# Two graph layers on eight cores: adjacency blocked on the host and read in 8 KB runs, a whole chunk's loads issued first

## The edit

The host stores each core's adjacency as `adj_b[c, g, h, p, :]`, so that one partition's two row tiles by 1024 columns are 2048 contiguous fp32, 8 KB. `mask` in SBUF becomes `[P, C1, T, TB]`, so that these land as 2 KB runs. A group is one DMA of 256 packets, not two of 512. GpSimd issues the eight groups of the first chunk before it waits for the row maximum, not two. Readers of the mask follow the new order; the buffers that share its memory in layer 1 move, and the diagonal is read by two DMAs.

```diff
-        mask = sb("mask", [P, T, N], F8)
+        mask = sb("mask", [P, C1, T, TB], F8)
+        own = mask[:, 0, :, 0:CW]
...
-        h1f = mask[:, :, CW:2 * CW].bitcast(F32)
-        uw = mask[:, :, 2 * CW:4 * CW].bitcast(BF16)
+        h1f = mask[:, 0, :, CW:2 * CW].bitcast(F32)
+        uw = mask[:, 1, :, :].bitcast(BF16)
...
             def load_mask(n):
                 c, g = divmod(n, G1)
                 if c:
-                    pool.wait_ge(adj_in[g], 32 * c)
-                for k in range(2 * c, 2 * c + 2):
-                    pool.dma_start(mask[:, g * JG1:(g + 1) * JG1, k * CW:(k + 1) * CW],
-                                   adj_v[:, g * JG1:(g + 1) * JG1, k * CW:(k + 1) * CW]).then_inc(adj_in[g], 16)
+                    pool.wait_ge(adj_in[g], 16 * c)
+                pool.dma_start(mask[:, c, g * JG1:(g + 1) * JG1, :].rearrange("p (h t) i -> p h (t i)", h=2),
+                               adj_b[c, g].rearrange("h p i -> p h i")).then_inc(adj_in[g], 16)
...
             pool.wait_ge(x_in[NG - 1], 16)
-            for n in range(2):
+            for n in range(G1):
                 load_mask(n)
             pool.wait_ge(rowmax, 1)
             pool.partition_all_reduce(amax[:, 1:2], amax[:, 0:1], P,
                                       bass.bass_isa.ReduceOp.max).then_inc(allmax, 1)
-            for n in range(2, C1 * G1):
+            for n in range(G1, C1 * G1):
                 load_mask(n)
...
-        in_maps.append({"x": own_first(nodes, core), "adj_t": rolled, **shared})
+        blocked = rolled.reshape(8, 2, 2, 128, 4, 1024).transpose(4, 0, 1, 3, 2, 5).reshape(4, 8, 2, 128, 2048)
+        in_maps.append({"x": own_first(nodes, core), "adj_b": np.ascontiguousarray(blocked), **shared})
```

More of the change, by code:

```diff
@@ L38, in __call__, with graph_layers @@
         self.settle(0)
-def graph_layers(nc, x, adj_t, w0, w0_t, att_src, att_dst, gat_w, gat_w_t, gat_a,
+def graph_layers(nc, x, adj_b, w0, w0_t, att_src, att_dst, gat_w, gat_w_t, gat_a,
                  e_wih_t, e_whh_t, e_bih, e_bhh, n_wih_t, n_whh_t, n_bih, n_bhh, out):
@@ L65, in graph_layers @@
     out_v = out.rearrange("(t p) f -> p t f", p=P)
-    adj_v = adj_t.rearrange("(t p) i -> p t i", p=P)
     h1_d = nc.dram_tensor("h1_d", (N, F), F32).ap().rearrange("(t p) f -> p t f", p=P)
@@ L151, in graph_layers @@
         nrow = est[:, :, :].rearrange("p b i -> p (b i)").bitcast(BF16)[:, 0:H * CW].rearrange("p (h i) -> p h i", h=H)
-        h1f = mask[:, :, CW:2 * CW].bitcast(F32)
-        uw = mask[:, :, 2 * CW:4 * CW].bitcast(BF16)
-        xh = mask[:, :, 4 * CW:4 * CW + H * 2 * F1 * 2].bitcast(F16).rearrange("p t (h s f) -> p t h s f", h=H, s=2)
+        h1f = mask[:, 0, :, CW:2 * CW].bitcast(F32)
+        uw = mask[:, 1, :, :].bitcast(BF16)
+        xh = mask[:, 2:4, :, :].rearrange("p c t i -> p (c t i)")[:, 0:T * H * 2 * F1 * 2].bitcast(F16)\
+            .rearrange("p (t h s f) -> p t h s f", h=H, s=2, f=F1)
         e_all = stats[:, :, 0:H]
@@ L310, in _ @@
             with nc.allow_non_contiguous_dma(reason="a matrix's diagonal has no run"):
-                diag = bass.AP(tensor=adj_t.tensor, offset=0, ap=[[N + 1, P], [P * (N + 1), Q], [1, 1]])
-                sp.dma_start(dn[:, :].unsqueeze(2), diag).then_inc(diag_in, 16)
+                for a in range(2):
+                    diag = bass.AP(tensor=adj_b.tensor, offset=a * (2 * TB * P + 2 * P),
+                                   ap=[[2 * TB + 1, P], [TB + P, 2], [1, 1]])
+                    sp.dma_start(dn[:, 2 * a:2 * a + 2].unsqueeze(2), diag).then_inc(diag_in, 16)
             for c in range(C1):
@@ L378, in _ @@
                                       bass.bass_isa.ReduceOp.max).then_inc(allmax, 1)
-            for n in range(2, C1 * G1):
+            for n in range(G1, C1 * G1):
                 load_mask(n)
-            whole = mask[:, :, :]
+            whole = mask[:, :, :, :]
             pool.wait_ge(const_ready, 4)
             for c in range(C1):
-                blocks = bass.AP(tensor=whole.tensor, offset=whole.offset + c * Q2 * (N + P),
-                                 ap=[whole.ap[0], [N + P, Q2], [1, P]])
+                blocks = bass.AP(tensor=whole.tensor, offset=whole.offset + (c * T + c * Q2) * TB,
+                                 ap=[whole.ap[0], [TB + P, Q2], [1, P]])
                 pool.wait_ge(w_done, (c + 1) * T)
@@ L395, in _ @@
                 rows = slice(k * Q2, (k + 1) * Q2)
-                pool.dma_start(m16[:, rows, :], mask[:, rows, 0:CW]).then_inc(wide_in[k], 16)
+                pool.dma_start(m16[:, rows, :], own[:, rows, :]).then_inc(wide_in[k], 16)
             pool.wait_ge(t_ready, 1)
@@ L761, in _ @@
                     if j % JG1 == 0:
-                        v.wait_ge(adj_in[j // JG1], 32 * (c + 1))
+                        v.wait_ge(adj_in[j // JG1], 16 * (c + 1))
                     if k == 0:
                         v.wait_ge(rel_first, 1)
-                        v.scalar_tensor_tensor(w[:, 0, 0:CW], rel[:, 0, 0:CW], es[:, 0:1], mask[:, 0, 0:CW],
+                        v.scalar_tensor_tensor(w[:, 0, 0:CW], rel[:, 0, 0:CW], es[:, 0:1], mask[:, 0, 0, 0:CW],
                                                ALU.add, ALU.mult).then_inc(w_first, 1)
                         v.wait_ge(rel_done, 1)
-                        v.scalar_tensor_tensor(w[:, 0, CW:TB], rel[:, 0, CW:TB], es[:, 0:1], mask[:, 0, CW:TB],
+                        v.scalar_tensor_tensor(w[:, 0, CW:TB], rel[:, 0, CW:TB], es[:, 0:1], mask[:, 0, 0, CW:TB],
                                                ALU.add, ALU.mult).then_inc(w_done, 1)
@@ L776, in _ @@
                     v.scalar_tensor_tensor(w[:, k % SLW, :], rel[:, k % 2, :], es[:, j:j + 1],
-                                           mask[:, j, c * TB:(c + 1) * TB],
+                                           mask[:, c, j, :],
                                            ALU.add, ALU.mult).then_inc(w_done, 1)
@@ L941, in _ @@
             v.tensor_tensor(y_t, cell_e, cell_n, ALU.add).then_inc(sum_ready, 1)
-            v.wait_ge(diag_in, 16)
+            v.wait_ge(diag_in, 32)
             v.wait_ge(y_turned, 1)
@@ L1060, in score_sums @@
                         for g in range(Q):
-                            i = (b * Q + g) * CW
-                            last = pe.matmul(banks[32 * g:32 * (g + 1), b, :], cols[:, j, :], mask[:, j, i:i + CW],
+                            k, i = (b * Q + g) // 2, (b * Q + g) % 2 * CW
+                            last = pe.matmul(banks[32 * g:32 * (g + 1), b, :], cols[:, j, :], mask[:, k, j, i:i + CW],
                                              start=j == 0, stop=j == T - 1, tile_position=(0, 32 * g))
@@ L1074, in support @@
                     for part in range(2):
-                        last = pe.matmul(bank[2], h2[:, j, part, :], mask[:, j, 0:CW],
+                        last = pe.matmul(bank[2], h2[:, j, part, :], own[:, j, :],
                                          start=j == 0 and part == 0, stop=j == T - 1 and part == 1)
@@ L1113, in _ @@
                 for g in range(Q):
-                    last = pe.matmul(banks[32 * g:32 * (g + 1), 0, 0:P], cols[:, j, :], mask[:, j, g * P:(g + 1) * P],
+                    last = pe.matmul(banks[32 * g:32 * (g + 1), 0, 0:P], cols[:, j, :], own[:, j, g * P:(g + 1) * P],
                                      start=j == 0, stop=j == T - 1, tile_position=(0, 32 * g))
```

## The computation

```python
h = relu(layernorm(x))                               # x: 4096 x 128
s = leaky(a_src[None, :] + a_dst[:, None]) * mask    # mask = adj > 0, 4096 x 4096
e = exp(s - max(s)) * mask
x = x + elu(e / sum(e) @ (h @ W.T))                  # layer 0
h = relu(layernorm(x))
# layer 1, with the diagonal taken out of adj
edge = gru(adj @ h, h)
node = gru(mean over 3 heads of softmax(scores by head, on edges) @ (h @ gat_W[k]), h)
x = x + diag(adj) * (edge + node)
```

## Where the time went without the edit

| what | us |
|---|---|
| time, median of 3 (lowest to highest) | 406.24 (403.6 to 407.03) |
| profiled execution, span of the slowest core (core 5) | 408.8 |
| spans of the eight cores | 398.2 to 408.8 |
| TensorE busy | 369.2 (90%) |
| VectorE busy | 305.4 (75%) |
| ScalarE busy | 285.8 (70%) |
| VectorE's weights (L776) waited for adjacency, 6 times | 22.0 |
| first four cast DMAs issued by GpSimd | 14.45 to 17.66 |
| GpSimd's all-reduce, then the next cast DMA | 31.00, 31.26 |
| last product of layer 0 (L1042) ends | 286.6 |
| xg load: VectorE's wait at L726, once | 0.6 |

### One profiled run, no edit

How to read it: one execution, slowest core, us unless ns; L and a number is a source line. 1 busy time by engine, 2 the same in 40 slices (tenths; PEclk the granted TensorE clock), 3 DMA queues, 4 the chain that set the end, 5 groups by cost and what they waited for, 6 DMA issues and landing times.

```text
span 408.8 us, 8652 instructions; the slowest of 8 cores (398.2 to 408.8 us)
## 1 busy us (share of the span) xinstructions
PE 369.2 (90%) x3644; PEld 335.6 (82%) x3644; DVE 305.4 (75%) x521; ACT 285.8 (70%) x376; POOL 69.0 (17%) x84
## 2 busy tenths in 40 slices
PE   3998994999999999999999799999988799988981
PEld 3897994999999999999999799999544578766740
DVE  3957762677899776899576799875746999899815
ACT  1597751676777895778885588892543799998941
POOL 1309311122212122112020700002300000050000
PEclk9999998899999999999999999999999999999996
DMA  6997999999999999999999999321999100000000
GB/s 158 156 77 39 85 133 80 77 77 79 73 83 76 99 84 123 99 76 88 100 77 122 104 76 81 27 67 37 263 264 217 27 2 3 0 2 2 2 0 26
DMA packets 60326, 33.34 MB, mean 82 GB/s; under 512 B 4448, under 2 KB 59776, under 8 KB 60288
## 3 DMA queue, kind: packets, MB, share of 16 engines
q0 software_dynamic: 37952, 20.98, 65.2%
q1 hardware_dynamic: 22336, 11.83, 12.2%
HBM read 76.29 MB, written 2.38 MB: 192 GB/s over the span
## 4 chain that ended last, share of the span: by engine, by line
PE 57%; DVE 15%; DMA 10%; ACT 7%; issue 5%; another core or an unknown queue 2%; POOL 1%; SPq 1%; DVEq 0%
PE banks L1042 40%; DMA mask<-in_adj_t 8%; PE banks L1160 5%; DVE w L776 5%; ACT mask L562 2%; PE banks L1075 2%; PE banks L967 2%; DMA xs<-in_x 2%; ACT rel L517 2%; PE banks L1023 1%; DVE mask L868 1%; PE banks L957 1%; DVE full L862 1%; POOL mask L364 1%
## 5 line engine op out<-in xcount | busy, mean ns | idle before, releaser
L1042 PE MATMUL banks<-hx,w 128*128 128x129 f32 x2048 | 234.5, 277 | 10.6 <-DVE w L776 10.4
L1042 PEld LDWEIGHTS banks<-hx,w 128*128 128x128 f32 x2048 | 231.9, 193 | 12.2 <-DVE w L776 11.1
L776 DVE SCALAR_TENSOR_TENSOR w<-rel,scal,mask 128x1024 f32<-128x1024 f32 x127 | 163.3, 1297 | 52.8 <-PE banks L1042 26.6
L517 ACT ACTIVATE rel<-rrow,scal 128x1024 f32<-128x1024 f32 x96 | 117.3, 1236 | 35.5 <-DVE w L776 35.0
L364 POOL DMA_DIRECT2D mask<-in_adj_t x64 | 47.9, 772 | 149.5 <-DMA mask<-in_adj_t 123.8
L562 ACT ACTIVATE mask<-mask,kb 128x512 int16<-128x512 bf16 x84 | 53.8, 708 | 3.4 <-DVE mask L878 3.3
L1160 PEld LDWEIGHTS banks<-mask 128*128 128x128 bf16 x768 | 45.1, 97 | 12.8 <-issue 6.3
L1160 PE MATMUL banks<-mask 128*128 128x129 f16 x768 | 50.3, 220 | 5.3 <-ACT mask L562 4.3
L517 ACT ACTIVATE rel<-banks,scal 128x1024 f32<-128x1024 f32 x31 | 37.2, 1204 | 23.0 <-DVE w L776 22.9
L878 DVE TENSOR_TENSOR mask<-m,est 128x2048 bf16<-128x2048 bf16 x24 | 30.3, 1262 | 0.0
L388 POOL TENSOR_TENSOR mask<-mask,off 128x1024 fp8e4<-128x1024 fp8e4 x4 | 10.1, 2531 | 59.4 <-DVE w L776 46.3
(11 more groups left out here) (206 smaller groups left out, 271.4 us busy)
## 6 DMA issues: line engine op xcount, KB each, us to landing
mask<-in_adj_t POOLq DMA_DIRECT2D x64, 256.0 KB, 50.0
m<-mask POOLq DMA_DIRECT2D x4, 1024.0 KB, 10.0
xs<-in_x SPq DMA_DIRECT2D x8, 256.0 KB, 6.4
xg<-in_x SPq DMA_DIRECT2D x4, 512.0 KB, 14.8
mask<-h_d SPq DMA_DIRECT2D x4, 512.0 KB, 7.4
rrow<-r_d SPq DMA_DIRECT2D x3, 512.0 KB, 10.5
h_d<-h SPq DMA_DIRECT2D x3, 512.0 KB, 15.1
h_d<-rel SPq DMA_DIRECT2D x1, 512.0 KB, 5.5
```

What stands on the lines that cost most here:

```text
L517: act.activation(rel[:, k % 2, :], rrow[:, c % 2, :] if c else wide, ACT.Relu, bias=nes[:, j:j + 1], scale=es2[:, j:j + 1]).then_inc(rel_d ...
L776: v.scalar_tensor_tensor(w[:, k % SLW, :], rel[:, k % 2, :], es[:, j:j + 1], mask[:, j, c * TB:(c + 1) * TB], ALU.add, ALU.mult).then_inc( ...
L1042: last = pe.matmul(acc[c % 2][it // PER][:, at:at + F1], w[:, k % SLW, it * P:(it + 1) * P], hx[:, j, 0:F1], start=j == 0 and it % PER == ...
```

## Timing with the edit

New time over old: 1.087, so slower.

| | before | with the change |
|---|---|---|
| time, median of 4 | 406.63 us | 441.04 us |
| ratio, 95% interval | 1 | 1.087 (1.0817 to 1.0923) |
| profiled span of the slowest core | 408.8 us | 440.4 us (core 6) |

The kernel became 8.7% slower. The prediction was slower too, but 419 us, with a range that ended at 431. Medians are over all executions, but the ratios leave out the slow ones, in which the cores of one die run at a lower clock, and they differ a little from the quotient of two medians even where none was slow (1.085 here).

The account below looks back on a forecast made before the run. TensorE's products were taken to set the pace while adjacency streams in. 406 - 12 (stalls) + 25 (gap), with about 1 us of low clock, made 420; the forecast was 419 us, 8 times in 10 between 395 and 431.

Parts of the forecast that it names:

- Turns of one packet: In the DMA engines, with both queues active, each moves one packet in turn: 1676 cast packets against 1614 in 14 us.
- The landing of xg: Reload of xg in layer 0: 128 packets per engine behind 8 KB packets, 128 x 0.423 = 54 us, some 30 us later.
- The gap in TensorE: In layer 0's products, VectorE's weights stop for the late xg and TensorE runs dry: 25 us added.
- the three buffers of weights: Between VectorE and TensorE, finished weights cover about 5 us of TensorE when VectorE stops.
- The later start: Before layer 0's products: no delay forecast; issuing eight loads before the row maximum counted only as a gain.
- the closed hole in the DMA engines: Around 30 us, issuing eight loads before the row maximum fills the engines (share 0.56 against 1.12), about 2.5 us of streaming.
- The vanished stalls: TensorE's waits for late adjacency: most of 10.6 us idle and about 2 us of low clock given back, 12 in all.
- The sum: Whole kernel: 406 - 12 + 25, with about 1 us of low clock, makes 420 us.
- The clock: TensorE's granted clock is low behind the gap, costing about 1 us.

## Review

### Why the prediction was right in its direction and wrong in its size

The prediction was 419 us, slower by 3%, because `xg` would arrive late; the measured time is 441.04 us, 8.7% slower.

**The main cause.** The change makes a cast packet read 8 KB, and while both queues have work the DMA engines move one packet of the cast queue for one of the hardware queue (964 against 965 in 25 us). The store of `h1` and the reload of `xg` are 2048 packets of 512 bytes, 128 on each DMA engine, so that each of them now sits behind an 8 KB packet. The reload lands 60.9 us after its issue, and 24.2 before; VectorE, which works in order, waits 37.2 us for it in the residual of the third chunk, and TensorE idles 36.1 us. With the stores of `h1` and the loads of `xg` in 4 KB packets, and nothing else altered, the wait is gone and the kernel takes 0.9745 of the time before (400.67 us beside 411.4), against 1.087 with the change. About 4 us of that is an earlier start of the products (38.0 us, not 42.2, on the slowest core); 35.7 us is TensorE's idle time, which falls from 36.1 to 0.4.

**Turns of one packet: right.** The prediction read from the old trace that the two queues take turns (1676 cast packets against 1614). With the change it is 964 against 965, with 4 KB cast packets 1426 against 1426. The Trainium skill's page "DMA: Bandwidth & Descriptors", section "Queues, rings and completion order", states that each DMA engine goes round-robin between its queues at packet granularity; the traces agree as far as turns go, one to one in packets as the profile counts them, at 2, 4 and 8 KB of the other queue's packets.

**The landing of xg: mis-sized.** The prediction took the 128 turns per DMA engine, 128 x 0.423 = 54 us, as the landing, and compared them with the old landing of 24.2 us. A pair took 415 ns (25 us x 16 / 964), so 128 pairs are 53 us: that part held. But a landing is longer than its turns. Before the change a pair took 134 ns (14 us x 16 / 1676), 17 us for 128, and the landing was 24.2; with the change it was 60.9: 7 to 8 us on top both times, and 11 us with 4 KB cast packets (39.8 less 128 x 224 ns). The trace of the change has both ends of it: the reload was issued at 145.4 us, but from 147 to 150 us only 22 packets of the hardware queue moved, where later it was some 120 in 3 us, and at the end 44 moved from 201 to 204 us and 9 from 204 to 207. The landings over packet length read so:

| cast packet reads | h1 and xg packets | xg lands after | longest wait for xg |
|---|---|---|---|
| 2 KB, the kernel before | 512 B | 24.2 us | 0.6 us |
| 2 KB, with the new layout and eight groups first | 512 B | 27.2 us | 5.2 us |
| 4 KB | 512 B | 39.8 us | 16.1 us |
| 8 KB | 512 B | 60.9 us | 37.2 us |
| 8 KB | 4 KB | 15.1 us | none |

The extra delay was thus 36.7 us where the prediction had 30.

**The gap in TensorE: mis-sized, and the step that failed most.** In the prediction 30 us less 5 for the three buffers of weights made a gap of 25. The measured wait was 37.2 us. The buffers did cover some 4 us: no weight was finished between 168.16 us (166.87 + 1.29) and 208.15 (206.87 + 1.28), 40 us, for 36.1 us of idle TensorE. What had been left out is that the interval without weights is longer than the wait, by the work of the residual before it and by the next weight itself, about 3 us. So 37.2 + 2.8 - 3.9 = 36.1 stands in place of 25. VectorE's timeline with the change, around the wait:

```profile
166.87 1.29 DVE L778 SCALAR_TENSOR_TENSOR w<-rel,scal,mask 128x1024 f32<-128x1024 f32 x1 [0.50 <-PE banks L1044]
168.60 0.56 DVE L725 SCALAR_TENSOR_TENSOR oe<-oe 128x384 f32<-128x384 f32 x1 [0.44 <-ACT oe L469]
206.40 0.56 DVE L728 SCALAR_TENSOR_TENSOR xg<-oe,xg 128x384 f32<-128x384 f32 x1 [37.24 <-DMA xg<-in_x]
206.87 1.28 DVE L778 SCALAR_TENSOR_TENSOR w<-rel,scal,mask 128x1024 f32<-128x1024 f32 x1
```

**The later start: missed altogether.** The prediction counted the eight early groups only as a gain (the closed hole in the DMA engines). But the all-reduce stands behind them on GpSimd, and everything waits for it. It came 5.8 us after the row maximum, not 0.9, and the first product of layer 0 at 42.2 us, not 35.5: +6.7 us on the slowest cores. Over all eight cores, all the kernels that were run read so:

| cast DMAs ahead of the all-reduce | h1 and xg packets | all-reduce behind the row maximum | first product |
|---|---|---|---|
| 4 of 512 packets, 2 KB (the kernel before) | 512 B | 0.1 to 2.7 us | 34.6 to 38.5 us |
| 4 of 512, 2 KB, new layout | 512 B | 0.1 to 1.1 us | 34.3 to 35.5 us |
| 2 of 256, 8 KB | 512 B | 0.1 to 2.0 us | 34.2 to 38.0 us |
| 8 of 256, 8 KB (the change) | 512 B | 2.0 to 5.9 us | 36.3 to 42.5 us |
| 16 of 512, 2 KB | 512 B | 5.4 to 9.0 us | 42.2 to 45.2 us |
| 16 of 256, 4 KB | 512 B | 6.4 to 11.6 us | 42.1 to 48.5 us |
| 8 of 256, 8 KB | 4 KB | 0.3 to 2.1 us | 35.6 to 38.0 us |
| 2 of 256, 8 KB | 4 KB | 0.1 us | 34.3 to 35.0 us |

Both more DMAs ahead and short packets in the other queue go with a later all-reduce. Why it is late stays open: the profile shows no releaser, and no run looked into GpSimd. What the later start costs in time depends on what follows. At 2 KB a packet, where sixteen DMAs go first, it is plain: 1.0119 with them, 0.9883 with four. With the change's own 8 KB packets it is not shown: with two early groups, not eight, the products started 4.2 us earlier on the slowest core, but the wait for `xg` stayed (37.9 us), TensorE idled 3.5 us more, and the time was 440.35 us against 441.04. With `xg` in 4 KB packets, eight early groups and two give the same ratio (0.9745 and 0.9753).

**The vanished stalls: right in size, by luck as to the cause.** The prediction put them at 10.6 us of idle TensorE and about 2 us of low clock, 12 in all. With the wait for `xg` out of the way the idle time is 0.4 us, with 231.2 us busy in place of 234.5: 10.2 + 3.3 = 13.5 us, of which 2.5 go into the later start (38.0 against 35.5 us); the time itself was 10.7 us under the kernel before (411.4 - 400.67). But the prediction gave most of this to the early issue, which closes the hole in the DMA engines at 30 us. With 8 KB cast packets, `h1` and `xg` in 4 KB packets and only two groups first, the hole was there (a share of 0.55) and no core waited for adjacency at all. With 2 KB packets, two groups first and nothing but the new layout, the waits were at most 2.7 us on any core, where the kernel before has 7.3 to 24.1. So the stalls went with the new layout of adjacency and, a little further, with long packets. That is not the whole account: with 4 KB cast packets in the same layout, waits for adjacency came back on three cores, up to 18.1 us, and no run shows why. What 4 KB packets for `h1` and `xg` alone would give the kernel before was not run.

**The sum, corrected.** On the slowest cores it is +6.7 (start) + 36.1 (gap) - 10.6 (old stalls) - 1.0 (busy time, in which the clock's losses at either stall are contained) = 31.2 us, and the profiled spans differ by 31.6.

**The clock.** The granted clock fell to a mean of 0.59 at 170 to 200 us, when TensorE was idle, and stood at 0.78 over the next 30 us, between the levels of 1.2 and 2.4 GHz. Then 173 products took 21.80 us (126 ns each), where full clock at 230 to 260 us gave 272 in 30.00 us (110 ns): 2.7 us lost. The prediction had about 1 us.

### What to carry to other kernels

Where two DMA queues share the engines, look at how many packets the small, urgent transfer has and how long the other queue's packets are: its landing is packets per engine times the sum of both, plus 7 to 11 us in these traces, so a longer bulk packet is paid for by the transfers that stayed short. Lengthen the packets of both or of neither. And before work is put ahead of a wait on a queue, ask who waits for what stands behind it: loads issued early to fill an idle stretch delayed the step that starts all the others, and the idle stretch had not been what held the kernel up.

### What the runs showed of the hardware that was not expected

- Blocking adjacency on the host and the mask by chunk, with 2 KB packets as before, made the kernel 1.2% faster by itself. At 80 to 110 us the cast queue moved 4752 packets on the slowest core where it had moved 4540, 4.7% more. Which of the two layouts does it wasn't separated. The packets, first of that run:

```profile
q0 software_dynamic: 4752, 2.36, 115.0%
```

- Going from 2 KB to 8 KB a packet gave the cast stream little: 373 ns for 8 KB is 12% less than four times the 105.7 ns of 2 KB, and 8% less than four times the 101.0 ns (30 us x 16 / 4752) of 2 KB in the new layout.
- The all-reduce on GpSimd began 22 and 25 us after the first cast DMA's issue on the slowest cores when sixteen DMAs went ahead of it (15.99 to 38.26 us at 2 KB, 16.93 to 41.99 us at 4 KB), and 17 to 21 us after it with the change's eight, though the DMA instructions themselves occupied GpSimd for only 12 and 6 us. With eight ahead of it and `xg` in 4 KB packets it was 16 to 17 us.
- An instruction of VectorE can take more than twice its time beside one of GpSimd: with two early groups a weight took 3.02 us, not 1.28, while GpSimd's `tensor_tensor` on the mask ran (4.27 us for two). A wait that ends 4 us earlier can meet other work.
